# Two graph layers: edges laid out by tile, products with features on the partitions, segment sums as scans along the free axis

**Profiler page.** The page is one execution under the profiler, slowest core; times in us unless marked ns, Lnnn a source line. Parts: engine busy times, 40 slices in busy tenths (PEclk is TensorE's granted clock), DMA queues, the critical chain, the costliest instruction groups (busy, mean ns, idle before and its releaser), DMA issues.

```text
span 1231.0 us, 17989 instructions
## 1 busy us (share of the span) xinstructions
PE 729.5 (59%) x5379; PEld 701.2 (57%) x5379; DVE 932.1 (76%) x3007; ACT 645.6 (52%) x1575; POOL 768.8 (62%) x1303
## 2 busy tenths in 40 slices
PE   2056765566276579999995057799999992000000
PEld 2045655455165579999994047699999992000000
DVE  1279999999998657778887997557787886999900
ACT  1259888898365633444435735824444445735410
POOL 6578888788887577778881000777778700037775
PEclk9567678887555579999997555579999996555555
DMA  7854544454332211111112022301211100001110
GB/s 202 179 182 151 167 154 149 137 157 143 99 105 95 85 59 59 60 59 59 60 56 69 0 91 119 125 19 59 73 60 60 60 27 14 1 18 46 46 45 32
DMA packets 46547, 104.03 MB, mean 85 GB/s; under 512 B 13168, under 2 KB 18731, under 8 KB 46196
## 3 DMA queue, kind: packets, MB, share of 16 engines
q1 hardware_dynamic: 30772, 81.37, 20.2%
q0 software_dynamic: 15680, 21.55, 6.8%
HBM read 68.53 MB, written 44.93 MB: 92 GB/s over the span
## 4 chain that ended last, share of the span: by engine, by line
POOL 42%; PE 21%; issue 14%; DVE 12%; ACT 6%; DMA 3%; SPq 0%; POOLq 0%; DVEq 0%; ACTq 0%
POOL xs L398 15%; PE ps_y L542 14%; POOL pause L386 13%; POOL xd L398 8%; POOL out L425 6%; DVE ysz L867 5%; DMA xs<-in_x,srcI 3%; ACT stage L618 2%; PE ps_k L511 2%; PE ps_k L529 2%; ACT ysz L716 2%; DVE work L1024 1%; ACT opT L581 1%; PE ps_t L522 1%; DVE ysz L972 1%
## 5 line engine op out<-in xcount | busy, mean ns | idle before, releaser
L618 ACT ACTIVATE stage<-stage,nm,rs 128x128 f32<-128x128 f32 x792 | 311.9, 480 | 77.3 <-DVE nm L809 76.8
L542 PE MATMUL ps_y<-wr,work 128*128 128x128 f32 x2744 | 314.1, 276 | 3.4 <-DVE work L1024 3.3
L542 PEld LDWEIGHTS ps_y<-wr,work 128*128 128x128 f32 x2744 | 310.6, 192 | 5.0 <-DVE work L1024 4.7
L1024 DVE SCALAR_TENSOR_TENSOR work<-typB,opT 128x896 f32<-128x896 uint8 x196 | 214.9, 1097 | 82.8 <-PE ps_y L542 82.6
L386 POOL MEMSET pause<- 128x224 uint8 x784 | 225.2, 287 | 42.0
L398 POOL DMA_INDIRECT xs<-h_table,posI x98 | 114.0, 1163 | 151.0 <-issue 151.0
L425 POOL DMA_INDIRECT out<-xd,outI x98 | 97.5, 995 | 141.0 <-ACT xd L666 111.4
L398 POOL DMA_INDIRECT xs<-x_table,posI x98 | 112.1, 1144 | 43.7 <-issue 33.7
L398 POOL DMA_INDIRECT xs<-in_x,srcI x98 | 100.6, 1026 | 45.2 <-issue 27.5
L511 PEld LDWEIGHTS ps_k<-wqk,opT 128*128 128x128 f32 x392 | 85.7, 330 | 67.1 <-ACT opT L581 67.1
L511 PE MATMUL ps_k<-wqk,opT 128*128 128x8 f32 x392 | 87.6, 361 | 56.6 <-ACT mats L581 49.4
(11 more groups left out here) (175 smaller groups left out, 1229.4 us busy)
## 6 DMA issues: line engine op xcount, KB each, us to landing
stage<-in_x SPq DMA_DIRECT2D x65, 384.0 KB, 3.2
out<-stage SPq DMA_DIRECT2D x65, 384.0 KB, 2.4
work<-src_cols SPq DMA_DIRECT2D x14, 448.0 KB
x_table<-xd SPq DMA_DIRECT2D x14, 448.0 KB, 2.6
h_table<-ysz SPq DMA_DIRECT2D x14, 448.0 KB, 2.5
ysz<-in_edge_attr SPq DMA_DIRECT2D x1, 5488.0 KB
xs<-in_x,srcI POOLq DMA_INDIRECT x98
typB<-typ_cols SPq DMA_DIRECT2D x1, 1568.0 KB, 9.1
```

The lines of the kernel that those rows point to most:

```text
L542: mm = pe.matmul(ps_y[:, u, t * P:(t + 1) * P], rows, wr[:, r, :], start=(r == 0 and t % 4 == 0), stop=(r == R - 1), skip_group_check=True)
L618: ins = a.activation(slot(c)[:, r, :], slot(c)[:, r, :], ACT.Identity, bias=nm[:, h, n:n + 1], scale=rs[:, h, n:n + 1])
L1024: STT(work[:, n % 2, :], grp(typB, g).rearrange("p a b -> p (a b)"), float(r), opT[:, q % 2, :], ALU.is_equal, ALU.mult).then_inc(m_mask[j ...
```

**Timings so far.**

| what | before |
|---|---|
| time, median of 3 runs (range) | 1229.93 us (1228.81 to 1230.13) |
| the profiled execution's own time; its span | 1232.81 us; 1231.0 us |
| VectorE busy | 932.1 us (76%) |
| GpSimd busy | 768.8 us (62%) |
| TensorE busy | 729.5 us (59%) |
| ScalarE busy | 645.6 us (52%) |
| row sums, L867, 294 of them | 102.3 us, 348 ns each |
| carries added, L972, 294 of them | 80.7 us, 346 ns each |
| relation products, L542, 2744 instructions | 314.1 us |
| share of the span in the chain that ended last: POOL; PE; issue; DVE | 42%; 21%; 14%; 12% |

**Reference program.**

```python
# x [50000,128], edges: src, dst [12500] (sorted by dst), edge_attr [12500,128], edge_type [12500] in 0..7
def L0(x):                                        # first layer
    h = x @ W_node.T + b_node
    e = edge_attr @ W_edge.T + b_edge
    msg = (h[src] + e) @ W_msg.T + b_msg
    return segment_sum(msg, dst) / maximum(degree, 1)[:, None]

def rgat(h, W, q, k, b):                          # W [8,128,128]
    xw = einsum('nf,rfg->rng', h, W)
    out_j, out_i = xw[edge_type, src], xw[edge_type, dst]
    logits = leaky_relu((out_i @ q + out_j @ k)[:, 0], 0.2)
    alpha = segment_softmax(logits, dst)
    return segment_sum(alpha[:, None] * out_j, dst) + b

x = layernorm(x + L0(x))
h = x
for l in range(2): h = relu(rgat(h, W[l], q[l], k[l], b[l]))
x = layernorm(x + h)
```

**Change tried.** Edges now lie along the free axis: edge t*128 + p is row p of tile t, so a tile holds 128 consecutive edges. The products run with the weights held and 512 and 384 edges moving, and give features by edges; a segment sum is one scan of 896 edges, whose last column is kept for the next group. Per-edge softmax values lie on 98 partitions of 128. The sums are turned back by TensorE for the rows that need it, and the attention weights are spread over the partitions by TensorE products with a broadcast column of the identity. The destination's rows are gathered in turns with the source's, so that a group of the first layer is finished before the next; the pauses behind each group are 7 instead of 14.

```diff
-    K_A = 2
+    K_A = 3
+    RESTS = 7
@@ gpsimd
-                for t in range(G):
-                    rest()
+                rest(RESTS)
...
-            gather(xs, x, srcI, xs_in[0], None)
-            gather(xd, x, dstG, xd_in, None)
+            for g in range(NG):
+                gather(g, xs, x, srcI, xs_in[0])
...
+                gather(g, xd, x, dstG, xd_in)
@@ tensor, first layer
-                for t in range(G):
-                    o = ps_y[:, 0, t * P:(t + 1) * P]
-                    pe.matmul(o, opT[:, 0, t * P:(t + 1) * P], m_node, start=True, stop=False)
-                    pe.matmul(o, opT[:, 1, t * P:(t + 1) * P], m_edge, start=False, stop=False)
-                    mm = pe.matmul(o, sel0, c_row, start=False, stop=True)
+                for lo, hi in HALVES:                      # (0, 512), (512, 896)
+                    pe.matmul(ps_y[:, 0, lo:hi], m_node[:], opT[:, 0, lo:hi], start=True, stop=False)
+                    mm = pe.matmul(ps_y[:, 0, lo:hi], m_edge[:], opT[:, 1, lo:hi], start=False, stop=True)
+                mm.then_inc(a_msg, 1)
+                if g:
+                    pe.wait_ge(f_rows[0], g)
+                    turn_group(xd, g - 1)
+                pe.wait_ge(a_scan, g + 1)
+                for t in range(G):
+                    mm = pe.transpose(ps_y[:, 0, t * P:(t + 1) * P], ys[:, g * G + t, :], ident)
+                mm.then_inc(x_T, 1)
+                if g:
+                    query_scores(0, g - 1, a_Ts, n)
@@ tensor, relation products
-                        for t in range(G):
-                            rows = (work[:, n % 2, :] if r else opT[:, u, :])[:, t * P:(t + 1) * P]
-                            mm = pe.matmul(ps_y[:, u, t * P:(t + 1) * P], rows, wr[:, r, :], ...)
+                        for lo, hi in HALVES:
+                            rows = (work[:, n % 2, lo:hi] if r else opT[:, u, lo:hi])
+                            mm = pe.matmul(ps_y[:, u, lo:hi], wr[:, r, :], rows, start=(r == 0), stop=(r == R - 1))
+                def key_scores(g):
+                    for t in range(g * G, g * G + G):
+                        mm = pe.matmul(ps_k[0:TL, 0:P], kpad[:, TL - 1 - t:2 * TL - 1 - t], ys[:, t, :], ...)
@@ tensor, sums of a relation layer
+            def sums(j):
+                for g in range(NG + 1):
+                    if g < NG:
+                        for t in range(G):
+                            c = g * G + t
+                            mm = pe.matmul(ps_y[:, g % 2, t * P:(t + 1) * P],
+                                           ident[0:TL, c:c + 1].to_broadcast([TL, P]), lg, start=True, stop=True)
+                        mm.then_inc(g_al[j], 1)
+                    if g:
+                        pe.wait_ge(g_act[j], g)
+                        for t in range(G):
+                            mm = pe.transpose(ps_t[:, t * P:(t + 1) * P], ys[:, (g - 1) * G + t, :], ident)
+                        mm.then_inc(g_T[j], 1)
@@ vector
-                for t in range(G):                         # scan_rows
-                    T.of(STT(row_of(ys, c), row_of(ysz, c), at(same, c), row_of(ys, c), ALU.mult, ALU.add))
-                for t in range(G):                         # whole_sums
-                    T.of(STT(row_of(ys, c), carry, at(pre, c), row_of(ys, c), ALU.mult, ALU.add))
+            def running_sums(g, n, done):
+                dve.wait_ge(sameB_in[n % 2], 16 * (n // 2 + 1))
+                ins = scan(cols_of(ys, g), sameB[:, n % 2, :], cols_of(ys, g), tail[:, 0:1] if g else 0.0, ALU.mult, ALU.add)
+                if g < NG - 1:
+                    T.step(ins)
+                    ins = v.tensor_copy(tail[:], ys[:, g * G + G - 1, P - 1:P])
+                ins.then_inc(done, 1)
...
+                def last_rows(g):
+                    dve.wait_ge(g_T[1], g + 1)
+                    T.step(TT(cols_of(xd, g), ps_t[:, 0:GD], cols_of(xd, g), ALU.add))
+                    dve.sem_inc(last_used, 1)
+                    stats7(xd, g, 0).then_inc(f_sum[1], 1)
+                    dve.wait_ge(f_sd[1], g + 1)
+                    row_scales(0, g % 2).then_inc(f_rs[1], 1)
+                for g in range(NG):
+                    dve.wait_ge(g_al[j], g + 1)
+                    TT(cols_of(ys, g), ps_y[:, g % 2, 0:GD], cols_of(ys, g), ALU.mult).then_inc(g_mul[j], 1)
+                    running_sums(g, (1 + j) * NG + g, g_scan[j])
+                    if j == 1 and g:
+                        last_rows(g - 1)
```

More of the change, by code:

```diff
@@ L61, in graph_layers @@
     TL = -(-E // P)
-    TL += -TL % G
     NG = TL // G
     EP = P * TL
-    FULL = E // TL
-    REST = E - FULL * TL
-    assert D == P and FULL == P - 1 and 0 < REST < TL and TL <= P
+    QF, LAST = E // P, E % P
+    GD = G * D
+    HALVES = ((0, 512), (512, GD))
+    SL = TL
+    FULL, REST = E // SL, E % SL
+    assert D == P and TL % G == 0 and NG % 2 == 0 and QF == TL - 1 and 0 < LAST < P
+    assert FULL == P - 1 and 0 < REST < SL
     BR = 6
@@ L235, in graph_layers @@
+        g_T = [sem(f"g_T{j}") for j in range(2)]; last_used = sem("last_used")
         refill = sem("refill")
@@ new lines, in _ @@
+            src_spread(0)
+            for c in range(2):
+                sp.dma_start(slot(c), x_bulk[:, c * BR:(c + 1) * BR, :]).then_inc(bulk_in[c], 16)
+            edges(0)
+            sp.wait_ge(flags_f, 1)
+            sp.dma_start(typ_rows, typ8).then_inc(flags_out, 16)
+            sp.dma_start(same_rows, same8).then_inc(flags_out, 16)
+            for c in range(2, SLOTS):
+                sp.dma_start(slot(c), x_bulk[:, c * BR:(c + 1) * BR, :]).then_inc(bulk_in[c], 16)
+            sp.wait_ge(flags_out, 32)
@@ new lines, in _ @@
+            same_spread(0)
+            same_spread(1)
+            typ_spread(0)
+            typ_spread(1)
+            for c in range(1, NG // 2):
+                edges(c)
+            sp.dma_start(wr[:], w_rel[0].rearrange("r f g -> f r g")).then_inc(w0_in, 16)
+            for k in range(1, K_A):
+                bulk_step(k)
+            for g in range(NG):
+                if g + 1 < NG:
+                    sp.wait_ge(p_step, g + 1)
+                    src_spread(g + 1)
+                bulk_step(K_A + 2 * g)
+                sp.wait_ge(a_scan, g + 1)
+                same_spread(g + 2)
+                bulk_step(K_A + 2 * g + 1)
+                sp.wait_ge(f_rows[0], g + 1)
+                sp.dma_start(grp(x1_rows, g), grp(xd, g)).then_inc(tab_out[0][g % 2], 16)
@@ L348, in _ @@
             for j in range(2):
[L349 removed]
                 if j == 1:
[L351 removed]
+                    sp.wait_ge(m_used[0], NG * (R - 1))
                     sp.dma_start(wr[:], w_rel[1].rearrange("r f g -> f r g")).then_inc(w1_in, 16)
[L353 to L356 removed]
@@ L375, in _, with rest @@
                                     pattern=[[-1, P + 2]], channel_multiplier=1).then_inc(consts, 1)
-            nc.gpsimd.affine_select(out=sel0, in_=sel0, compare_op=ALU.not_equal, fill=1.0, base=0,
-                                    pattern=[[0, P]], channel_multiplier=1).then_inc(consts, 1)
             rests = [0]
-            def rest():
-                for half in range(2):
+            def rest(n):
+                for _ in range(n):
                     if rests[0]:
@@ L418, in _ @@
                     pool.wait_ge(tab_out[j][u], 16 * NG // 2)
-                gather(xs, tables[j][0], posI, xs_in[j + 1], EP - 1, ready=(a_norm, refill)[j])
+                for g in range(NG):
+                    pool.wait_ge((a_norm, refill)[j], g + 1)
+                    gather(g, xs, (x1_table, h1_table)[j], posI, xs_in[j + 1], EP - 1)
             for b in range(SLOTS):
@@ L515, in relation_products @@
[L515 to L534 removed]
+            carry_product(carryF, t0[:, P - 1:P], 1)
@@ new lines, in _, with turn_group @@
+            pe.wait_ge(deg_r, 1)
+            pe.transpose(ps_s[:, 3 * P:3 * P + TL], rcp[:], identQ).then_inc(deg_T, 1)
+            pe.wait_ge(wrT_s, 1)
+            for a in range(2 * R):
+                mm = pe.matmul(ps_k[:, a:a + 1], wT[:, a, :], qk[:, a // R, 0:1], start=True, stop=True)
+            mm.then_inc(wqk_p, 1)
+            pe.wait_ge(mix_s, 2)
+            turned = [0]
+            def turn_group(buf, g):
+                pe.wait_ge(a_Ts, turned[0])
+                for t in range(g * G, g * G + G):
+                    mm = pe.transpose(ps_t[:, (t - g * G) * P:(t - g * G + 1) * P], buf[:, t, :], ident)
+                mm.then_inc(a_T, 1)
+                turned[0] += 1
@@ new lines, in _, with relation_products, turn_rows, products @@
+            pe.wait_ge(f_rows[0], NG)
+            turn_group(xd, NG - 1)
+            query_scores(0, NG - 1, a_Ts, turned[0])
+            def relation_products(j):
+                def turn_rows(g):
+                    pe.wait_ge(xs_in[j + 1][g % 2], (g // 2 + 1) * (16 * G))
+                    if g:
+                        pe.wait_ge(m_Ts[j], g)
+                    elif j == 1:
```

(186 more changed lines are left out.)

967 lines of the change are left out of this document (392 added, 575 removed).

**Outcome.** Slower: a run takes 4.8% more time than it did.

The changed kernel takes 1290.38 us (1287.83 to 1292.42, 8 runs) where the kernel before takes 1230.57 us: ratio 1.0481, 95% interval 1.0467 to 1.0495. It is 60 us slower.

The account below looks back on a forecast made before the run. Different engines bound the kernel in turn: VectorE in the first layer, TensorE in the relation products, the scatter at the end. Gains of 16 + 5 + 5 + 5 + 37 = 68 us gave about 1162; predicted 1165 us, 1110 to 1215.

Parts of the forecast that it names:

- 5, 5 and 5 us for the stages behind it: Behind the first layer: 5 us earlier each from first relation products, the stretch between layers, and the shorter second product stage.
- The first layer's size: First layer: 26 us a group, 14 groups from about 35 us ending near 400 us, 16 us earlier.
- The bad case: First layer: each group waits through TensorE, ScalarE and VectorE, 34 us; ends near 510, kernel 1260 us; slower had 0.11.
- The relation products: Both layers' products: first pace falls from POOL's 14.8 to TensorE's about 14.5 us, 5 earlier; shorter second stage 5 more.
- Between the layers: Sums and queries between the layers: about 67 + 64 us against 136 up to 808 us, so 5 earlier.
- 49 us for carries and bias: Before the change, 672 to 765 us: read as 34 us of scans and 49 us of carries and bias.
- The end: Final scatter: starts some 18 us behind the softmax instead of 55, then needs 14 x 9.0 us; 37 earlier.
- The short operations: VectorE's new scan over 896 elements: about 2 us each, estimated from two short scans, replacing row sums and carry additions.

**Why the prediction was wrong.**

**The main cause.** The change turned the first layer from two overlapped streams into one serial loop per group. Before, a group's source rows and its destination rows were handled in separate passes over all groups, with VectorE busy for 96% of the time from 100 to 300 us. After, both are finished within the group, and three engines hand each other work several times a round: 30.1 us a group, with VectorE busy for 21 of them. The table that the next layer gathers from was complete 72 us later (491.8 instead of 419.4 us), which is more than the 60 us that the kernel lost. 4.7 us of each round were 12 ScalarE normalizations of bulk rows that nobody in the loop waited for, issued ahead of the copy of turned rows that TensorE waits for. With these moved into ScalarE's gap, and one index load moved forward in SyncE's queue so that it doesn't wait for them, a group takes 25.0 us and the kernel 1224.6 us instead of 1290.4. With one ScalarE root moved as well, 23.9 us and 1206.6 us. No computation was taken away in either and VectorE stayed busy for 21 us a group, so volume was not what made the changed kernel slow; order was. With both moved the layer's table is complete at 409.0 us, 10 us earlier than before the change. The stages behind it had come out 13 us shorter, and the two together are the 23 us by which that kernel is below the one before. The Trainium skill, in "TensorE: Matmul & The Clock Gate", section "Architectural detail: the array is 16× 32×32, not 1× 128×128", calls ScalarE's and VectorE's queues strict first-in-first-out; the trace agrees: TensorE stood idle for 10.4 us before the turned edge rows, while the copy it needed had its data and started only behind a root, 2.8 us of the destination's rows and 4.7 us of bulk rows.

**Where the 127 us went.** The prediction added 16 us for the first layer, 5, 5 and 5 us for the stages behind it and 37 us for the end, 68 us less in all, and the trace is 59 us longer. The first layer came out 72 us longer instead of 16 shorter, which is 88 of the 127 us. The rest of the kernel came out 13 us shorter instead of 52.

**The first layer's size: the step that failed.** The prediction had 26 us a group from 35 us on and an end near 400 us. It had VectorE's sum of durations about right (22.7 us; the trace has 21.0), gave ScalarE 15.6 us (it was busy for 19.3) and knew that ScalarE stood in a chain with TensorE. But it guessed how much of the chain overlapped, 3.3 us over VectorE's sum, instead of walking one round in program order. Walked, the round from the scan at 345.2 us to the one at 374.2 us is 29 us: 6 us of scan, index step, first bulk statistics and the sum with the destination's rows, 2.2 us of row statistics, 3.4 us until the root behind the second bulk statistics is out, 3 us and 4.3 us of normalizations, 3.7 us of copies and turning, 4.7 us of products, 1.6 us of copy, root and scales. Over 12 rounds the mean was 30.1 us, and 4.1 us for each of 14 groups are 57 us. The first group's statistics also began at 50.5 us and not at 35, another 15 us: the first bulk steps had to follow one another before it. And the first round, from the scan at 66.1 us to the one at 103.7 us, took 37.6 us, 7.5 more than the mean; VectorE stood 7.9 us of it before the load of the second group's indices. These are 80 of the 88 us.

**The bad case was named with the right mechanism.** The prediction gave as the strongest way to slower that each group waits through the whole chain of the three engines, at 34 us a group and 1260 us in all, and gave slower a chance of 0.11. The mechanism was the likely case, not the tail: every such hand-over was written in the diff, and the order on ScalarE and in SyncE's queue decided between 30 and 25 us. The size was not right: a group took 30.1 us, the table was complete at 491.8 us instead of near 510, and the kernel was still slower than 1260 us because the later gains were 13 us and not 52. The 1260 doesn't follow from the prediction's own terms either: 94 us more and 52 us less than 1230 give 1272.

**The relation products: expected 5 and 5 us less, measured 5 and 8 more.** The prediction let the pace fall to 14.5 us a group. With weights held and 512 and 384 edges moving, the same columns pass through TensorE: 12.5 us of products a group, 1.5 us of scores and 0.8 us of turning, 14.8 us as before. TensorE was already full (209 of 210 us in layer two before, 211 of 220 after), so only its pauses could change. Once in each layer VectorE now takes the queries per edge in one long step (8 corrections, a product and a reduction over 1024 values, 5.4 us). TensorE stood idle for 5.0 us behind it in both layers (565.1 to 570.1 us in the first, 940.5 to 945.5 us in the second), where the old step left 0.4 us in each. That is about the size of the loss in the first layer and of 5 of the 8 us in the second; no run took the step out.

**Between the layers: expected 5 less, measured 2 more.** The sums took 73 us and the queries 66, against 67 and 64 in the prediction. Each was near, but the 8 us by which both are over are more than the 5 us that were to be gained. The prediction's 49 us for carries and bias before the change is also misread (26.9 and 15.3 us of VectorE's time, 42 together), but its sum doesn't use it.

**The end: expected 37 us less, measured 28.** The first scatter was issued 36 us behind the last product instead of 73, 37 us earlier as forecast, and 18 us behind the softmax as forecast. The scatter itself then took 147 us where it had taken 137 and the prediction had 126. In both kernels 10 us lie between the last issue and the end of the span, which the 126 leave out, and in the changed one some issues were stretched, as the last section says.

**The short operations.** That a scan of 896 values costs about 2 us was right: 2.083 us. The Trainium skill, in "DVE: opcode table, instruction layouts, handler registers and perf-mode slots", section "6. Datapath and trigger behaviour", states that the built-in scan runs at half throughput; the trace agrees, with 1.09 us for a VectorE product of the same 128x896 values.

**What was ruled out, and what stays open.** With 14 pauses instead of 7 the changed kernel took 1291.7 us and a group 30.0, so the denser gathers neither help nor hurt: with 7 pauses they were done at 335 us, more than 150 us ahead of the layer's end, and with 14 at 403 us, still ahead of it. TensorE's clock was lower than before the change (0.73 and 0.81 in the two windows from 100 to 300 us), but it didn't have to come back for the time to come back: the two kernels that recovered it ran the layer at a mean granted clock of 0.61 and 0.57, against 0.59 in the changed one. What a clock at full level inside the loop would give stays open. 24 extra products a group raised the mean to 0.71, but TensorE had idled again before the loop's own products. In the round looked at the granted clock was back at 0.50 for the first of them, they took as long as before, and the kernel took 1288.8 us.

**What to carry to other kernels.**

When a change fuses two passes into one per group, list one round in program order for every engine and every queue and follow the longest path once around; sums of busy time per engine bound the round only from below (here 21 us against 30). In an in-order queue, work that nobody waits for belongs behind what releases another engine, and best into the gap in which that engine answers. Moving work later also moves the stores and loads that stand behind it in a DMA queue: look for the second loop before judging the first (11 us gained with ScalarE's order alone mended, 66 with the index load moved too).

**What the runs showed of the hardware that was not expected.**

A GpSimd issue that started inside one of VectorE's scans was stretched. In the changed kernel's timeline of the scatter (start, us, engine, line) an issue takes 0.98 us, also the one that starts inside a product of VectorE (L1084), and the one that starts inside a scan 1.90 us:

```profile
1154.43 1.08 DVE L1084 TENSOR_TENSOR ys<-ps_y,ys 128x896 f32<-128x896 f32 x1
...
1155.23 0.98 POOL L442 DMA_INDIRECT out<-xd,outI  x1 [0.30 <-issue]
1155.55 2.08 DVE L942 TENSOR_TENSOR_SCAN ys<-sameB,tail,ys 128x896 f32<-128x896 uint8 x1
1156.52 1.90 POOL L442 DMA_INDIRECT out<-xd,outI  x1 [0.30 <-issue]
...
1158.73 0.98 POOL L442 DMA_INDIRECT out<-xd,outI  x1 [0.30 <-issue]
```

This happened once in each of 11 groups (1.90 to 2.30 us instead of 0.98), about 10 us of the scatter's 147, as much as it grew. The same trace has the cases to set beside it. The 11 issues that started inside the product L1084 and the 12 inside the sum L1076, which have one input in PSUM, took 0.98 to 1.04 us. An issue that was already running when a scan began took 0.98 us each time. The gathers of the first layer, 0.94 us otherwise, were stretched inside scans too (7 of 8, to 1.7 to 2.8 us), and mostly inside L877, an addition of two SBUF tiles (13 of 14, to 1.1 to 1.7 us). They had time to spare there. The Trainium skill, in "GPSIMD Engine Reference", section "1. Specifications", names SBUF interfaces that GpSimd shares with VectorE, with contention where a VectorE instruction has two SBUF inputs. The scan and L877 have two, L1084 and L1076 one, and the trace agrees; no run took the scans out of the scatter.
